# Further expert tiles: TensorE reads the chosen expert's weights at a register's address, in place of a copy by DVE

**Profile.** One profiled execution on the slowest core, in us unless ns is written; L12 is line 12 of the kernel. 1 busy time (PEld: TensorE's weight loads), 2 busy tenths in 40 slices (PEclk: granted clock), 3 DMA queues, 4 the chain that ended last, 5 costly groups with the idle time before them and its releaser, 6 DMA issues. The chain is left out here.

```text
span 410.5 us, 7669 instructions; the slowest of 8 cores (400.5 to 410.5 us)
## 1 busy us (share of the span) xinstructions
PE 249.9 (61%) x3052; PEld 189.7 (46%) x3052; DVE 227.3 (55%) x510; ACT 146.7 (36%) x276; POOL 162.8 (40%) x185
## 2 busy tenths in 40 slices
PE   0030595987865977776585599620405988877660
PEld 0020443545744746654353356520305888877550
DVE  2548469237126252543938676567656966786520
ACT  1032153253421401240240547621333756655430
POOL 6610052462308020320403535345153566676533
PEclk9999996799786556655855559955555999999995
DMA  8798012005102200220022132340351233322311
GB/s 180 140 217 179 2 42 56 2 3 147 50 2 63 74 0 4 78 60 0 13 66 57 41 95 71 75 128 0 94 156 39 51 48 55 55 41 37 53 20 19
DMA packets 21603, 25.79 MB, mean 63 GB/s; under 512 B 4268, under 2 KB 16816, under 8 KB 21568
## 3 DMA queue, kind: packets, MB, share of 16 engines
q1 hardware_dynamic: 18112, 21.18, 20.8%
q0 software_dynamic: 3456, 4.13, 6.9%
HBM read 22.37 MB, written 2.93 MB: 62 GB/s over the span
## 5 line engine op out<-in xcount | busy, mean ns | idle before, releaser
L548 POOL TENSOR_TENSOR wexps<-stage,wexps 128x576 f16<-128x576 f32 (+2 forms) x32 | 47.1, 1490 | 51.8 <-ACT wexps L1236 51.8
L844 POOL DMA_INDIRECT out_dram<-yg,row_out x18 | 34.2, 1898 | 29.5 <-DMA out_dram<-yg,row_out 14.0
L869 PE MATMUL banks<-ident,z 108*128 108x108 f16 x108 | 11.3, 287 | 54.5 <-DVE z L1411 54.5
L869 PEld LDWEIGHTS banks<-ident,z 108*128 108x128 f16 x108 | 9.0, 139 | 56.7 <-DVE z L1411 37.5
L1703 DVE TENSOR_TENSOR he<-he,he 128x384 f16<-128x384 f32 x36 | 19.8, 559 | 18.9 <-ACT he L1341 18.8
L835 POOL DMA_INDIRECT xg<-z_rows,row_in x18 | 22.5, 1252 | 16.9 <-DVE row_in L1647 5.5
L1241 ACT ACTIVATE xT<-banks 128x972 f16<-128x972 f16 x10 | 9.8, 980 | 46.3 <-PE banks L869 46.3
L781 POOL TENSOR_SCALAR rstd<-mv 108x3 f32<-108x3 f32 x10 | 2.8, 280 | 58.3 <-DVE mv L1384 58.3
L1288 ACT ACTIVATE prob<-banks 108x1800 f32<-108x1800 f32 x6 | 10.0, 1672 | 41.0 <-PE banks L992 41.0
L1236 ACT ACTIVATE wexps<-stage 128x768 f16<-128x768 f32 (+1 forms) x32 | 23.2, 756 | 2.4 <-DMA stage<-in_L_ffn_W_dram 2.3
L904 PE MATMUL banks<-cwrep,prob 112*108 112x192 f32 (+1 forms) x24 | 8.2, 531 | 23.1 <-DVE prob L1433 23.1
(11 more groups left out here) (243 smaller groups left out, 700.7 us busy)
## 6 DMA issues: line engine op xcount, KB each, us to landing
xin<-in_x_dram SPq DMA_DIRECT2D x12, 392.0 KB, 6.9
stage<-in_L_ffn_W_dram SPq DMA_DIRECT2D x16, 288.0 KB, 3.3
stage<-in_L_ffn_W_dram SPq DMA_DIRECT2D x8, 384.0 KB, 3.5
stage<-in_L_ffn_W_dram SPq DMA_DIRECT2D x16, 192.0 KB, 3.5
z_rows<-z SPq DMA_DIRECT2D x2, 324.0 KB
stage<-in_L_attn_mlp_w_dram SPq DMA_DIRECT2D x2, 288.0 KB, 3.4
out_dram<-hx SPq DMA_DIRECT2D x2, 243.0 KB
stage<-in_L_attn_mlp_w_dram SPq DMA_DIRECT2D x1, 384.0 KB, 4.0
```

Of the source, the lines that this page charges most:

```text
L548: engine.tensor_tensor(dst[1], stage[slot_of[k]][r, 0:n], dst[0][r], ALU.subtract).then_inc(done, 1)
L844: pool.indirect_dma_start(out=out, out_offset=rows_of(row_out, i), in_=yg[i % NYG][:, :], in_offset=None, compute_op=ALU.add).then_inc(add ...
L869: ins = nc.tensor.transpose(o[:, part * L + t * P:part * L + (t + 1) * P], s.x16[:, t, part * DA:(part + 1) * DA], ident16[0:P, 0:P])
```

**Timings so far.**

| What | Value |
|---|---|
| Time, median of 3 runs | 408.77 us (405.07 to 411.94) |
| Profiled execution, span of core 5, its slowest | 410.5 us |
| Granted clock, core 5, mean | 0.765 |
| TensorE matmul busy | 249.9 us (61%) |
| DVE busy | 227.3 us (55%) |
| ScalarE busy | 146.7 us (36%) |
| GpSimd busy | 162.8 us (40%) |
| DVE copy of the first-layer weights (L1693) | 959 ns, x10 |
| DVE copy of the second-layer weights (L1698) | 802 ns, x10 |
| Granted clock from 320 to 390 us | 1.00 |

**Task.**

```python
def _L0_ffn_ref(x, Wg, bg, W1, b1, W2, b2):
    xt = x.reshape(-1, D)                       # D = 192, 8 experts, hidden 768
    gate = xt @ Wg + bg
    scores, idx = jax.lax.top_k(gate, 2)
    h = gelu(jnp.einsum('td,edh->eth', xt, W1) + b1[:, None, :], approximate=False)
    y = jnp.einsum('eth,ehd->etd', h, W2) + b2[:, None, :]
    comb = jnp.sum(one_hot(idx, 8) * scores[..., None], axis=1)
    return jnp.einsum('te,etd->td', comb, y)
```

**Change tried.** The two buffers and DVE's two copies a tile are gone, with DVE's wait for the last cut piece of weights ahead of the tiles. TensorE itself reads the expert's number into a register once in each further tile, before the first layer, and its matmuls of both layers take their weights from the resident table at an address computed from that register.

```diff
-        spare = Region(block_w.start, block_w.size)
-        spare_w = [spare.take(f"spare_w{i}", [128, EC], fp16) for i in range(2)]
...
-        def weights_of(i):
-            return wexp[i] if i < NE else spare_w[i % 2]
+        def weights_of(i, expert):
+
+            return wexp[i] if i < NE else wexps[:, bass.ds(expert, 1), :].rearrange("p e c -> p (e c)")
...
             def first_layer(i, half):
                 pe.wait_ge(gT_read, i + 1)
                 if i < NE:
                     wait_cut(pe, NPB + PER_EXPERT * (i + 1))
-                else:
-                    pe.wait_ge(spare_w1, i - NE + 1)
+                elif half == 0:
+                    if i == NE:
+                        pe.wait_ge(which_ready, 1)
+                    expert_of[i] = pe.value_load(which_i[0:1, i - NE:i - NE + 1], min_val=0, max_val=NE - 1)
                 if i >= 2:
                     pe.wait_ge(hid_read, 2 * (i - 2) + half + 1)
-                w, z = w1_of(weights_of(i)), zg[i % NZ]
+                w, z = w1_of(weights_of(i, expert_of.get(i))), zg[i % NZ]
...
             def second_layer(i):
-                w = w2_of(weights_of(i))
-                if i >= NE:
-                    pe.wait_ge(spare_w2, i - NE + 1)
+                chosen_w = weights_of(i, expert_of.get(i))
+                w = w2_of(chosen_w)
...
-                mm(o, ones128[:, :], b2_of(weights_of(i)), start=True, stop=False)
+                mm(o, ones128[:, :], b2_of(chosen_w), start=True, stop=False)
...
-                V.tensor_scalar(which_i[:, :], which[:, :], float(NE - 1), None, ALU.min)
+                V.tensor_scalar(which_i[:, :], which[:, :], float(NE - 1), None, ALU.min).then_inc(which_ready, 1)
...
-            def spare_first(i):
-
-                dve.wait_ge(hid_full, 2 * (i - 2) + 2)
-                expert_of[i] = dve.value_load(which_i[0:1, i - NE:i - NE + 1], min_val=0, max_val=NE - 1)
-                V.tensor_copy(spare_w[i % 2][:, 0:W1C], wexps[:, bass.ds(expert_of[i], 1), 0:W1C].rearrange("p e c -> p (e c)"))\
-                    .then_inc(spare_w1, 1)
-
-            def spare_second(i):
-                dve.wait_ge(y_full, i - 1)
-                V.tensor_copy(spare_w[i % 2][:, W1C:EC], wexps[:, bass.ds(expert_of[i], 1), W1C:EC].rearrange("p e c -> p (e c)"))\
-                    .then_inc(spare_w2, 1)
...
-            wait_cut(dve, len(all_pieces))
             for i in range(NT):
-                if NE <= i + 1 < NT:
-                    spare_first(i + 1)
-                if i >= NE:
-                    spare_second(i)
                 low(i, 0)
                 low(i, 1)
```

More of the change, by code:

```diff
@@ L570, in early_fusion_moe_kernel @@
         y_read = sem("y_read")
-        spare_w1 = sem("spare_w1")
-        spare_w2 = sem("spare_w2")
+        which_ready = sem("which_ready")
         added = sem("added")
@@ L1161, in slots_T @@
                 ins.then_inc(gT_full, 1)
+            expert_of = {}
             def first_layer(i, half):
@@ L1685, in further_tiles @@
                         link(V.tensor_reduce(tokc[:, :, part, NE:NT], by_expert[:, :, :, :], axis=AX.X, op=ALU.add))
-            expert_of = {}
-            def spare_first(i):
-                dve.wait_ge(hid_full, 2 * (i - 2) + 2)
-                expert_of[i] = dve.value_load(which_i[0:1, i - NE:i - NE + 1], min_val=0, max_val=NE - 1)
-                V.tensor_copy(spare_w[i % 2][:, 0:W1C], wexps[:, bass.ds(expert_of[i], 1), 0:W1C].rearrange("p e c -> p (e c)"))\
-                    .then_inc(spare_w1, 1)
-            def spare_second(i):
-                dve.wait_ge(y_full, i - 1)
-                V.tensor_copy(spare_w[i % 2][:, W1C:EC], wexps[:, bass.ds(expert_of[i], 1), W1C:EC].rearrange("p e c -> p (e c)"))\
-                    .then_inc(spare_w2, 1)
             def low(i, half):
```

**Estimate beforehand.** Before, further tiles were bound by scatter issue, gather transfer and both TensorE layers; then TensorE's tile exceeds 4.9 us. About +1.3 us on ten tiles, less the 0.3, plus a little at the end: about +11, 419 us, range 407 to 434.

**Outcome.** Run time went up by 1.2%.

The changed kernel takes 413.02 us (median of 4 runs, 411.33 to 416.95) against 407.85 us for the kernel before in the same measurements. The ratio is 1.0123, with a 95% interval from 1.0066 to 1.018: slower, by 2.7 to 7.3 us. Times are medians of all runs, but ratios are made from the fast runs alone, so a ratio is not exactly the quotient of the two times beside it.

A forecast was written before the change was run, and what follows sets the result against it.

The forecast's parts named there:

- TensorE's queue gets an operation for each view and becomes the bottleneck: Further tiles: address arithmetic for each weight view, up to 30 + 19 matmuls, lifts TensorE's tile above the present 4.9 us.
- A tile of TensorE's takes 6.2 us: Further tiles of the expert stage: TensorE's tile becomes 5.0 to 7.4 us, in the middle 6.2, above the present 4.9.
- The first layer's extra: First-layer matmuls of a further tile go from 56 ns to between 82 and 113, adding 0.8 to 1.7 us.
- The second layer's extra: Second-layer matmuls of a further tile go from 83 ns to at most 140, adding 0 to 1.0 us.
- The load: Reading the expert's number on TensorE's queue once a further tile, with check and arithmetic, adds 0.5 to 1.0 us.
- About 1.3 us more on each of ten tiles, and a little more at the end: Expert stage: TensorE's 6.2 us against 4.9 lengthens each further tile; the end grows where nothing hides behind scatters.
- The copies are off the chain, and their absence relieves GpSimd by 0.3 us a tile: DVE's two copies a tile, 1.76 us together, do not set the pace; removing them eases GpSimd's issues, 0.3 us allowed.
- The strongest way to the other side: If equal views share one register operation and the queue works ahead, TensorE stays within its slack: about 406 us.

**Why the prediction had the right direction and twice the size.**

Forecast were 419 us, about 11 more than before; measured were 413.02 against 407.85 us, 5.2 more.

The main cause of the loss: each distinct weight view at a register's address puts an operation of 46 ns on TensorE's own queue, ahead of a matmul that takes 56 ns (1.68 us for 30). The first layer of a further tile has 24 of them and went from 1.68 to about 3.3 us. With the load of the expert's number (0.4 to 0.5 us) TensorE's tile went from about 3.7 to 5.7 us, above the 5.1 us at which the further tiles had followed one another, with GpSimd's scatters and gathers as the pace. With all 30 first-layer matmuls still at the register's address but only 4 address operations a tile, the first layer took 2.0 us and the kernel 404.7 us, 0.9881 of the kernel before; the change has 1.0123.

- **TensorE's queue gets an operation for each view and becomes the bottleneck.** Right, though matmuls with the same view share an operation. After the change the chain of waits is TensorE alone in the further tiles, where it had been scatters and gathers. With the registers taken up and the copies kept as well, the ratio was 1.0132, the same as the change's within the noise. With the first layer alone taken off the register, the kernel took 404.0 us, 0.9814 of before.
- **A tile of TensorE's takes 6.2 us, in a range of 5.0 to 7.4.** Measured 5.7 on the mean of all cores. The first layer's extra, forecast at 0.8 to 1.7 us, is about 1.6, near the top of it. The Trainium skill, page "TensorE: Matmul & The Clock Gate", section "Wait — 56ns, not 53.3ns?", gives about 56 ns between matmuls of 128 columns at full clock. The rows of before agree: 30 take 1.68 us at a granted clock of 1.00. The second layer's extra, forecast at 0 to 1.0, is 0.07, besides at most 0.07 for the bias: beside its matmuls of 83 ns the operations are hidden. The errors of the two layers partly cancel in the 5.7. The load, forecast at 0.5 to 1.0, is 0.4 to 0.5. Shared views (37 operations for 49 matmuls) were named only as a way to the other side.
- **About 1.3 us more on each of ten tiles, and a little more at the end.** This is the step that failed, in both of its parts. It took the extra of TensorE's tile, 6.2 us over an old spacing of 4.9, ten times and straight to the end of the kernel: 13 us and about 1 more. On the mean of the 8 cores the spacing went from 5.1 to 5.7 us, 0.6 more for 1.3. From the first to the last first-layer matmul of the further tiles the time grew from 47.7 to 54.6 us, 6.9 for the 13 forecast. And the stretch from there to the end shrank from 16.9 to 12.8 us. TensorE had been running ahead: when its last matmul started (396.0 us on the profiled core), three scatters were still to be issued, one every 4.3 us. In the change (401.1 us) the one before the last had just been issued, and only the last was left. The forecast gave the end a plus; it was -4.1 us. With 0.2 us ahead of the further tiles, the stage's sum is +3.0 us in the profiles; the times give +5.2, with an interval from 2.7 to 7.3 that holds both.
- **The copies are off the chain, and their absence relieves GpSimd by 0.3 us a tile, which is taken off.** The relief is there and larger than forecast, so the copies did help to set the old pace; and it does not belong in this sum. With neither copies nor registers the kernel took 0.9883 of the time before, and the expert stage 95.8 us for 100.5, so about 0.5 us a tile. With the copies made but neither read nor waited for, all of this was gone (ratio 1.0026). But in the changed kernel GpSimd waits for TensorE, so the relief buys nothing there: putting the copies back beside the registers moved the stage by 0.6 us only. The change is thus the small difference of two larger amounts: without the copies 4.7 us of the stage come free, and the registers take 7.7 us back (95.8 to 103.5). All of that comes with the second half of the first layer's address operations: with only the first half of that layer at the register's address the stage took 94.7 us.
- **The strongest way to the other side: views share an operation, the queue works ahead, about 406 us.** Its first half is true (24 operations for 30 matmuls), its second is not in the first layer. With half as many operations in that layer it came about: 403.3 us, 0.9816 of before.

**What to carry to other kernels.**

An address from a register is cheap for one large copy and dear for a row of short matmuls: count the distinct views per matmul, and compare the queue's time with the matmul's. Here the layer with 83 ns matmuls hid its operations, and the one with 56 ns matmuls did not. When an engine that runs ahead of a slower queue gets slower, first count how far ahead it was: what is lost up to its last instruction is partly got back behind it. And a DVE copy that nobody waits for can still be on the critical path, if indirect DMAs of GpSimd set the pace.

**What the runs showed of the hardware that was not expected.**

- The whole 4.7 us that the copies cost comes without any semaphore between them and what they delay, and TensorE hardly ever waited for DVE (0.02 us a core in the further tiles before, against 10.4 us for gathers). A scatter was issued in 1.58 us with no copy beside it and in 3.66 us with two copies (0.95 and 0.80 us) in its time; gathers went from 0.99 to 2.29 us on a core where they fell beside the copies. The Trainium skill, page "SBUF — State Buffer", section "SBUF: two separate sides", tells of this: DVE in certain copies holds a memory port that GpSimd needs to write its DMA's descriptors. The trace agrees in effect, 1.58 against 3.66 us; that it is the port was not tested. The two copies cover 1.67 us of that scatter, and it grew by 2.08, so their time alone does not make up the whole of it.
- With many of them, an address operation of 46 ns made the first layer longer by more than its own time. From the start of its first matmul to the end of its last the layer takes 1.84 us without operations, 2.00 with 4, about 2.6 with 12 and 3.3 with 24, so an operation costs about 40 ns in the first case and about 60 in the other two. What makes up the rest is open.
- The kernel whose second layer alone used the register had a shorter expert stage (94.2 us) than the one without registers (95.8). Single cores range from 92.4 to 97.6 and from 93.5 to 97.1 us, and whether the difference is more than scatter is open.
